# Outlook attention and a binarized depthwise convolution on eight cores: the logits' bias as a row of the matmul, evictions of two taps, and new orders of the engines

## The chip, the cores and the metric

The kernel runs on the 8 cores of one Trainium2 chip. The batch of 32 images is split over the cores, four images to each, and the cores don't exchange anything. The metric is the time of one execution on the device in microseconds (us), that of the slowest core.

## The reference

The input x has the shape (32, 56, 56, 96). Two residual layers follow each other:

```python
x = x + outlook(groupnorm(x), W_v, W_a, b_a, W_o, b_o)
x = x + depthwise3x3(groupnorm(x), sign(clip(w, -1, 1)))

def outlook(x, W_v, W_a, b_a, W_o, b_o):           # 12 heads of 8 channels, 3x3 taps, stride 2
    v = x @ W_v                                    # values at all 56x56 pixels
    a = mean_2x2(x) @ W_a + b_a                    # logits at 28x28 windows: 12 heads x 9 x 9
    a = softmax(a * 8 ** -0.5, over the last 9)
    out = a @ patches_3x3(v)                       # nine new pixels for each window and head
    return fold(out) @ W_o + b_o                   # overlapping windows are added up
```

The group norm has 32 groups of three channels. The logits' matrix W_a gives 972 numbers for each window, and b_a is one number for each of the 972.

## The kernel before

Channels lie on partitions, pixels in the free dimension. Each core has four images of its own. Image 0 is called SHARED: its heads are split over images 1 to 3 and ride there as lanes 96 to 127, so that the product stream below runs for three images on 128 lanes in place of four images on 96. Image number 4 in the tables is image 0's tail. Each image is cut into two halves (15 and 14 rows of 28 windows: 420 and 392 windows), and the halves are taken in the order (0,0), (1,0), (0,1), (1,1), (2,0), (2,1), (3,0), (3,1), image first.

For each half the steps are: pool 2x2 pixels (`pa`, columns, L579; `pb`, rows, L588); normalize the pooled pixels (`pnorm`, L626); nine matmuls of TensorE, one for each of the nine taps over which the softmax runs (`log`, L1184), each with 108 outputs (9 x 12 heads) on partitions; nine evictions from the matmul's bank (PSUM) to `att` (`logr`), which add the bias; then the softmax over the nine taps, which lie next to each other in `att[108, windows, 9]`: maximum (L1086), difference (`sub`, L596), exponential (L976 on ScalarE), sum (L1092), reciprocal (`inv`, L1098), its scaling (`up`, L981), multiplication (`mul`, L604); then the split of the result into two f16 parts, the rounded one (`high`, L635 and L637) and the rest (`low`, L613). The parts go by DMAs of SyncE's queue into `stack`, from which TensorE can spread them over lanes (`stack` L742 and L747, `xstack` L772 and L778 for the riders, which come by way of HBM: `stash`, L756). Maximum, sum and reciprocal run in thirds of a half (5 or 4 rows of windows: 1260 or 1008 numbers of `att`), `sub`, `mul` and `low` in thirds or, for the first two halves, in ninths (252 or 504 numbers). A `logr` reads one bank, 420 or 392 numbers next to each other, and writes to `att` with a step of nine numbers (36 bytes). It is an activation with a bias on ScalarE (L626) or a `tensor_scalar` addition on VectorE (L628). The first two halves use four banks of `bc`, which nothing else needs yet, and the later ones two banks called `side`, shared with all other matmuls of this kind.

The values are a matmul with W_v (L1192) and an eviction (`Vr`, L635 or L637). Then comes the product stream, 64 products for each of images 1 to 3. A product has three steps: `bcast` (L1208), in which TensorE spreads the weights of two terms over 128 lanes into a pair of banks of `bc`; `product` (L1111), in which VectorE multiplies these 2x392 weights by the value patches; and `add` (L1226), in which TensorE multiplies the two terms by W_o and adds them up in a bank (two matmuls, each in two passes of weights). For some products GpSimd adds the two terms first (`pre`, L885), and `add` is then one matmul. `yout` (L989) evicts a finished class of output pixels.

The convolution works on strips of eight rows: `ctr` (L1012, ScalarE) does the middle tap and `tap` (L1121, VectorE) the eight others, or GpSimd does them (`ptap` L892, with products `signed` of ScalarE, L1027), or TensorE (`conv`, L1253). Before it, the second group norm's statistics (`ga1`, `gb1`, `norm1`, L854 to L878) are made, and `rim` (L715, L718) normalizes the image. Strips are turned back by TensorE (`out`, L1165), evicted (`outr`, L1036) and stored. `warm` (L1274) are matmuls on zeros that nothing reads.

The order on each engine is written out by hand in five tables of text, SYNC, TENSOR, SCALAR, VECTOR and GPSIMD (L85 to L235): a step is `kind:image.half.piece`, each engine runs its table from left to right, and waits between engines are made from the tables (`after`). A step late on one engine holds all behind it on that engine. SYNC's `setup:0.0` loads the matrix of the groups (`grp`), `wa`, `ba`, the convolution's weights and `sel`; `setup:0.1` loads the weights that are needed later.

```python
scaled(engine, step, att[buffer(i, h)][:, 0:ROWS[h] * WIN, k], bank[0:QN, 0:ROWS[h] * WIN], None,
       ba[:, k:k + 1])                                  # logits: one eviction
after(pe, ("logr", *HALVES[(n - 4) // KK], (n - 4) % KK))   # a bank of bc is free again
sp.dma_start(grp[:, :], group).then_inc(group_in, DMAS)
for dst, src in ((wa[:, :, :, :], W_a), (ba[:, :], b_a), (wc, w_conv), (sel[:, :, :], select)):
```

## Time and profile before

| what | value |
|---|---|
| median of three runs | 501.83 us (501.5 to 504.63) |
| the profiled execution | 501.41 us |
| its span, first to last instruction of core 2, the slowest | 499.6 us |
| spans of the other cores | 494.6 to 498.6 us |
| TensorE's granted clock, mean of core 2 | 0.98 |

The trace is that of one execution, and times in it count from the first instruction of core 2. PE is TensorE, DVE is VectorE, ACT is ScalarE, POOL is GpSimd, SP is SyncE. "PEld" is the load of a matmul's weights, which runs beside the matmul before. A row of a group ends with the engine's idle time before the instruction and with what ended it. A name such as `att<-bc` says what is written and what is read; "x12" is a count of instructions.

### The profile page before, as it was taken

How to read it: one execution, taken by the hardware profiler on the slowest of the kernel's cores; microseconds unless marked ns; L12 is line 12 of the kernel's file. 1: busy time of each engine (PE TensorE's matmuls, PEld its weight loads, DVE VectorE, ACT ScalarE, POOL GpSimd, SP SyncE). 2: the span in 40 equal slices, each digit the busy share in tenths (PEclk: the TensorE clock that was granted, in tenths of full speed). 3: DMA queues.
4: the chain of work that ended last, by engine and by line, in shares of the span. 5: the costliest groups of instructions: out<-in, count | busy, mean ns of one | idle time of the engine just before them, and what ended most of it. 6: DMA issues, size and time to landing. Idle time of an engine off the chain costs nothing.

```text
span 499.6 us, 6214 instructions; the slowest of 8 cores (494.6 to 499.6 us)
## 1 busy us (share of the span) xinstructions
PE 461.7 (92%) x1906; PEld 258.1 (52%) x1906; DVE 442.5 (89%) x490; ACT 288.1 (58%) x462; POOL 378.6 (76%) x324
## 2 busy tenths in 40 slices
PE   5899897997998999999999989999999999999983
PEld 3765654553543455444554545555546554454542
DVE  4489996899896899999888999999999999985993
ACT  4789985991543775655655353416216533159884
POOL 5357995697779598589779989868757956727895
PEclk9899997999998999999999999999999999999997
DMA  7614374400378704205340065006810000000122
GB/s 159 190 31 113 98 196 109 114 28 0 65 86 115 114 6 101 52 0 50 60 97 1 1 101 135 28 0 99 159 25 14 14 16 28 16 0 14 56 69 83
DMA packets 23736, 33.00 MB, mean 66 GB/s; under 512 B 3368, under 2 KB 22112, under 8 KB 23672
## 3 DMA queue, kind: packets, MB, share of 16 engines
q1 hardware_dynamic: 23704, 32.62, 31.6%
q8 instruction: 15, 0.25, 0.2%
q14 instruction: 17, 0.14, 0.1%
HBM read 11.82 MB, written 9.49 MB: 43 GB/s over the span
## 4 chain that ended last, share of the span: by engine, by line
PE 52%; POOL 16%; DVE 11%; issue 9%; ACT 5%; DMA 4%; SPq 1%; POOLq 0%; ACTq 0%; DVEq 0%
PE acc L1226 24%; PE bc L1208 11%; POOL home L892 7%; PE side L1184 4%; DVE prod L1111 4%; PE side L1192 3%; POOL part L613 3%; PE acc L1224 3%; DMA part_stash<-part 3%; POOL att L604 2%; PE bc L1184 2%; PE acc L1274 2%; DVE top L1092 2%; PE side L1157 2%; POOL prod L885 2%
## 5 line engine op out<-in xcount | busy, mean ns | idle before, releaser
L1226 PE MATMUL acc<-prod,wo 128*128 128x392 f32 x524 | 196.2, 497 | 2.3 <-POOL prod L885 2.3
L1111 DVE TENSOR_TENSOR prod<-bc,VAL 128x784 f32<-128x784 f32 x192 | 180.2, 962 | 15.0 <-PE bc L1208 11.0
L885 POOL TENSOR_TENSOR prod<-prod 128x392 f32<-128x392 f32 x122 | 126.8, 1050 | 55.9 <-DVE prod L1111 55.7
L1226 PEld LDWEIGHTS acc<-prod,wo 128*128 128x128 f32 x524 | 96.3, 190 | 61.8 <-POOL prod L885 10.7
L1208 PE MATMUL bc<-stack,sel 128*128 128x392 f16 x432 | 100.6, 337 | 10.1 <-DVE prod L1111 9.0
L1208 PEld LDWEIGHTS bc<-stack,sel 128*128 128x128 f16 x432 | 39.7, 98 | 77.3 <-DVE prod L1111 30.0
L1121 DVE SCALAR_TENSOR_TENSOR strip<-XP,taps,strip 96x448 f32<-96x448 f32 x98 | 66.5, 678 | 7.2 <-ACT strip L1012 6.1
L613 POOL TENSOR_TENSOR part<-att,part 108x1260 f16<-108x1260 f32 (+3 forms) x24 | 62.9, 2633 | 6.7 <-ACT part L635 3.1
L626 ACT ACTIVATE att<-side,ba 108x392 f32<-108x392 f32 (+1 forms) x48 | 45.1, 981 | 28.6 <-PE side L1184 27.5
L892 POOL TENSOR_TENSOR home<-home,signed 96x448 f32<-96x448 f32 x48 | 54.9, 1146 | 7.5 <-ACT signed L1027 3.9
L604 POOL TENSOR_TENSOR att<-att,top 108x504 f32<-108x504 f32 (+3 forms) x28 | 47.3, 1705 | 8.2 <-ACT top L981 7.9
L596 POOL TENSOR_TENSOR att<-att,top 108x1260 f32<-108x1260 f32 (+3 forms) x29 | 52.1, 1813 | 1.1 <-DVE top L1086 1.1
L1184 PE MATMUL side<-pooled,wa 96*108 96x392 f32 (+1 forms) x108 | 46.6, 531 | 4.0 <-ACT att L626 3.2
L635 ACT ACTIVATE part<-att 108x1260 f16<-108x1260 f32 (+1 forms) x15 | 35.6, 2381 | 9.2 <-POOL att L604 8.6
L976 ACT ACTIVATE att<-att 108x1260 f32<-108x1260 f32 (+1 forms) x24 | 29.0, 1216 | 13.4 <-POOL att L596 12.0
L1086 DVE TENSOR_REDUCE top<-att 108x140 f32<-108x1260 f32 (+1 forms) x24 | 33.1, 1410 | 1.1 <-ACT att L626 1.1
L1092 DVE TENSOR_REDUCE top<-att 108x140 f32<-108x1260 f32 (+1 forms) x24 | 33.5, 1404 | 0.6 <-ACT att L976 0.6
L1274 PEld LDWEIGHTS acc<-idn 96*96 96x96 f32 x268 | 30.6, 172 | 5.5 <-issue 5.5
L1274 PE MATMUL acc<-idn 96*96 96x112 f32 x268 | 32.7, 270 | 0.0
L1192 PE MATMUL side<-XN,wv 96*96 96x392 f32 (+1 forms) x64 | 28.1, 542 | 2.1 <-DVE VAL L637 1.2
L1184 PEld LDWEIGHTS side<-pooled,wa 96*108 96x108 f32 x108 | 18.0, 181 | 19.5 <-ACT att L626 9.0
L1027 ACT ACTIVATE signed<-XP,taps 96x448 f32<-96x448 f32 x32 | 21.0, 662 | 12.1 <-POOL home L892 11.9
(119 smaller groups left out, 581.6 us busy)
## 6 DMA issues: line engine op xcount, KB each, us to landing
tok_in<-in_x SPq DMA_DIRECT2D x35, 168.0 KB, 3.7
stack<-part SPq DMA_DIRECT2D x18, 275.3 KB
out<-tok_out SPq DMA_DIRECT2D x28, 168.0 KB, 2.1
stack<-part SPq DMA_DIRECT2D x18, 256.9 KB
part_stash<-part SPq DMA_DIRECT2D x6, 275.3 KB
stack<-part_stash SPq DMA_DIRECT2D x6, 275.3 KB
part_stash<-part SPq DMA_DIRECT2D x6, 256.9 KB
stack<-part_stash SPq DMA_DIRECT2D x6, 256.9 KB
```

The source lines that it names most:

```text
L596: ins.tensor_tensor(att[b][:, c, :], att[b][:, c, :], over_taps(top[b][:, c]), ALU.subtract).then_inc(done(engine, step), 1)
L604: ins.tensor_tensor(att[b][:, c, :], att[b][:, c, :], over_taps(top[b][:, c]), ALU.mult).then_inc(done(engine, step), 1)
L613: ins.tensor_tensor(low, a4(i, h)[:, :, r], high, ALU.subtract).then_inc(done(engine, step), 1)
L626: ins = nc.scalar.activation(to, source, ACT.Identity, scale=1.0 if scale is None else scale, bias=bias)
L885: nc.gpsimd.tensor_tensor(p[:, 0, :], p[:, 0, :], p[:, 1, :], ALU.add).then_inc(done("gpsimd", ("pre",)), 1)
L892: nc.gpsimd.tensor_tensor(y, y, signed[:, pool_taps.index((i, part, n)) % 2, :, :], ALU.add).then_inc(done("gpsimd", ("ptap",)), 1)
L1111: nc.vector.tensor_tensor(prod[:, slot_no(i, g) % PRODUCTS, :, :].rearrange("c a (i j) -> c a i j", j=WIN), b, v, ALU.mult).then_inc(done( ...
L1121: nc.vector.scalar_tensor_tensor(home(i)[:, rows_of_strip(part), :] if last else y, around(i, part, t), sg[:, t:t + 1], y, ALU.mult, ALU.a ...
L1184: nc.tensor.matmul(bank[0:QN, 0:ROWS[h] * WIN], wa[:, k, :, :], pooled[:, 0:ROWS[h], :], start=True, stop=True).then_inc(done("tensor", (" ...
L1208: last = nc.tensor.matmul(banks(i, g)[0:LANES, a, 0:UNIT], sel[:, which, :], stack[h][:, qi, ki * TAPS + kj, si:si + HALF, sj:sj + WIN], s ...
L1226: last = nc.tensor.matmul(acc[0:LANES, 0:UNIT], wo[:, :], prod[:, slot_no(i, g) % PRODUCTS, a, :], start=False, stop=s == LAST[c] and a == ...
L1274: nc.tensor.matmul(bank[0:CH, 0:moving.shape[-1]], idn[0:CH, 0:CH], moving, start=True, stop=True).then_inc(done("tensor", ("warm",)), 1)
```

## The change

- **Bias.** `wa` gets a 97th row, loaded from b_a, `pooled` gets a 97th row of ones (one `memset` of VectorE at the start), and the logits' matmul contracts 97 rows in place of 96. The evictions become copies: an activation without a bias array on ScalarE, `tensor_copy` on VectorE. b_a is loaded in one row of 972 numbers in place of 108 rows of nine. TensorE's first `log` also waits for the memsets.
- **Two taps per eviction.** For the halves (0,0) and (1,0) a pair of neighbouring taps is evicted by one instruction: it reads two banks (2 KB apart) window by window, alternating between them, and writes two numbers next to each other, 840 in all, with a step of 36 bytes. Nine evictions become five, four pairs and a single. ScalarE has two pairs of (0,0) and all five instructions of (1,0), VectorE two pairs and the single of (0,0). A half now takes ten places in the round of the four banks, so that each pair stands in two neighbours.
- **New orders.** All five tables are new. Counts that move: `logr` on ScalarE 60 to 48, on VectorE 12 to 16; `mul` on VectorE 8 to 11, on GpSimd 28 to 19; `sub` on VectorE 7 to 6, on GpSimd 29 to 24; `low` on VectorE 12 to 10, on GpSimd 24 to 20; `high` on VectorE 9 to 7, on ScalarE 15 to 17; `Vr` on VectorE 10 to 9; `rim` on VectorE 5 to 4; `pre` on GpSimd 122 to 131; `pa` and `pb` of half (0,0), and one more `pb`, from VectorE to GpSimd; `warm` 151 to 174. The pieces of (1,0) are thirds in place of ninths. SYNC has `setup:0.0` ahead of three loads of image 1 and `setup:0.1` behind them.

The edits outside the tables:

```diff
-        wa = sb("wa", [CH, KK, KK, HEADS])
-        ba = sb("ba", [QN, KK])
+        wa = sb("wa", [CH + 1, KK, KK, HEADS])
...
-        pooled = sb("pooled", [CH, ROWS[0], WIN])
+        pooled = sb("pooled", [CH + 1, ROWS[0], WIN])
...
         def early_no(step):
-            return HALVES.index(step[1:3]) * KK + step[3]
+            return HALVES.index(step[1:3]) * (KK + 1) + step[3]
+
+        def taps_of(step):
+            _, i, h, k = step
+            return 2 if k < KK - 1 and ("logr", i, h, k + 1) not in DONE else 1
...
         def logits(eng, engine, step):
             _, i, h, k = step
-            if i == SHARED:
-                eng.wait_ge(weights_in, DMAS * N_W)
             after(eng, *passes("low", *half_before(i, h, 2)))
+            many = taps_of(step)
+            after(eng, *(("log", i, h, k + n) for n in range(many)))
+            n = ROWS[h] * WIN
+            if many == 2:
+                copied(engine, step, att[buffer(i, h)][:, 0:n, k:k + 2],
+                       bc[early_no(step) // 2 % 2][0:QN, :, 0:n].rearrange("q a n -> q n a"))
+                return
             bank = bank_of(eng, "log", i, h, k)
-            scaled(engine, step, att[buffer(i, h)][:, 0:ROWS[h] * WIN, k], bank[0:QN, 0:ROWS[h] * WIN], None,
-                   ba[:, k:k + 1])
+            copied(engine, step, att[buffer(i, h)][:, 0:n, k], bank[0:QN, 0:n])
...
-                    for dst, src in ((wa[:, :, :, :], W_a), (ba[:, :], b_a), (wc, w_conv), (sel[:, :, :], select)):
+                    for dst, src in ((wa[0:CH, :, :, :], W_a), (wa[CH:CH + 1, :, :, :], b_a), (wc, w_conv), (sel[:, :, :], select)):
...
+            nc.vector.memset(pooled[CH:CH + 1, :, :], 1.0).then_inc(pads_zero, 1)
...
                     if n >= 4:
-                        after(pe, ("logr", *HALVES[(n - 4) // KK], (n - 4) % KK))
+                        n_before = n - 4 if (n - 4) % (KK + 1) < KK else n - 8
+                        after(pe, evicted_by(*HALVES[n_before // (KK + 1)], n_before % (KK + 1)))
...
                     pe.wait_ge(weights_in, DMAS * N_W)
+                    pe.wait_ge(pads_zero, N_PADS)
```

and of the tables the start of SYNC:

```diff
-load:0.1 load:0.6 load:0.5 load:0.0 load:0.3 load:0.2 load:0.4 setup:0.1 load:1.1 load:1.6 load:1.5 setup:0.0
+load:0.1 load:0.6 load:0.0 load:0.5 load:0.4 load:0.3 load:0.2 setup:0.0 load:1.1 load:1.6 load:1.5 setup:0.1
```

Three places of VectorE's order follow, in each the old order first. The first is the end of the two first halves' softmax, before the first product. The lines after the change are L645 for a copy (L628, L637 before), L612 for `mul` (L604), L621 for `low` (L613), L596 for `pb` (L588), L1104 and L1110 for sum and `inv` (L1092, L1098).

```order
L1092 TENSOR_REDUCE top<-att 108x140 x2
L1098 RECIPROCAL top<-top 108x140 x2
L604 TENSOR_TENSOR att<-att,top 108x504
L628 TENSOR_SCALAR att<-side,ba 108x392
L637 CAST part<-att 108x9x5x28 x2
L613 TENSOR_TENSOR part<-att,part 108x9x2x28 x4
L613 TENSOR_TENSOR part<-att,part 108x9x28
L613 TENSOR_TENSOR part<-att,part 108x9x2x28
```

```order
L1104 TENSOR_REDUCE top<-att 108x140
L1110 RECIPROCAL top<-top 108x140
L612 TENSOR_TENSOR att<-att,top 108x1260 x2
L645 COPY att<-side 108x392
L645 CAST part<-att 108x9x5x28 x2
L645 COPY att<-side 108x392
L621 TENSOR_TENSOR part<-att,part 108x9x5x28 x3
```

Behind the sums stood one `mul` of 504 numbers, and now two of 1260; six small `low` became three of 1260; a second eviction came in.

The second place is in the product stream, from the last product of image 1 to the sixth of image 2 (L1111 is `product` before, L1123 after; L1098 is the maximum after).

```order
L1111 TENSOR_TENSOR prod<-bc,VAL 128x784 x3
L1092 TENSOR_REDUCE top<-att 108x140
L1098 RECIPROCAL top<-top 108x140 x2
L1111 TENSOR_TENSOR prod<-bc,VAL 128x784
L604 TENSOR_TENSOR att<-att,top 108x1260
L1111 TENSOR_TENSOR prod<-bc,VAL 128x784 x3
```

```order
L1123 TENSOR_TENSOR prod<-bc,VAL 128x784 x2
L612 TENSOR_TENSOR att<-att,top 108x1008
L1123 TENSOR_TENSOR prod<-bc,VAL 128x784
L1104 TENSOR_REDUCE top<-att 108x140
L1123 TENSOR_TENSOR prod<-bc,VAL 128x784
L1110 RECIPROCAL top<-top 108x140
L1123 TENSOR_TENSOR prod<-bc,VAL 128x784
L645 COPY att<-side 108x420
L612 TENSOR_TENSOR att<-att,top 108x1260
L645 CAST part<-att 108x9x5x28
L1123 TENSOR_TENSOR prod<-bc,VAL 128x784 x2
```

Between these products one `mul` became two, and an eviction and a cast came in.

The third place is the end of the stream: the last product, the convolution's taps (L1121 before, L1133 after), and the two `rim` of image 3 (L718 before, L729 after).

```order
L1111 TENSOR_TENSOR prod<-bc,VAL 128x784
L1121 SCALAR_TENSOR_TENSOR strip<-XP,taps,strip 96x448 x4
L1121 SCALAR_TENSOR_TENSOR home<-XP,taps,strip 96x448
L1121 SCALAR_TENSOR_TENSOR strip<-XP,taps,strip 96x448 x7
L1121 SCALAR_TENSOR_TENSOR home<-XP,taps,strip 96x448
L718 TENSOR_SCALAR XP<-home,stats 96x28x56 x2
```

```order
L1123 TENSOR_TENSOR prod<-bc,VAL 128x784
L1133 SCALAR_TENSOR_TENSOR strip<-XP,taps,strip 96x448 x4
L1133 SCALAR_TENSOR_TENSOR home<-XP,taps,strip 96x448
L1133 SCALAR_TENSOR_TENSOR strip<-XP,taps,strip 96x448 x7
L1133 SCALAR_TENSOR_TENSOR home<-XP,taps,strip 96x448
L1133 SCALAR_TENSOR_TENSOR strip<-XP,taps,strip 96x448 x7
L1133 SCALAR_TENSOR_TENSOR home<-XP,taps,strip 96x448
L729 TENSOR_SCALAR XP<-home,stats 96x28x56 x2
```

Thirteen taps stood between the last product and `rim:3.0`, and now 21.

## Rows read from the trace of the kernel before

**Rows 1.** Part 1 of the page: busy time and instructions of each engine.

```profile
PE 461.7 (92%) x1906; PEld 258.1 (52%) x1906; DVE 442.5 (89%) x490; ACT 288.1 (58%) x462; POOL 378.6 (76%) x324
```

**Rows 2.** Stretches: length, busy time (instructions) of each engine, clock, DMA, GB/s.

```profile
30.70:84.80 54.10, 47.73 (x286) 32.18 (x285) 52.35 (x50) 47.49 (x77) 47.14 (x42) 0.96 0.44 116
101.00:173.10 72.10, 65.71 (x231) 34.49 (x229) 62.46 (x56) 37.84 (x55) 59.42 (x31) 0.98 0.48 69
173.10:291.70 118.60, 115.20 (x411) 60.38 (x411) 113.83 (x109) 68.34 (x83) 101.28 (x73) 1.00 0.23 42
291.70:438.10 146.40, 142.53 (x574) 78.16 (x573) 142.36 (x182) 56.09 (x101) 107.54 (x102) 1.00 0.27 52
```

**Rows 3.** Waits, whole run: engine and its waits, total us, count, longest.

```profile
PEld bc L1208 <- DVE prod L1111: 30.0, 55, 2.2
...
DVE prod L1111 <- PE bc L1208: 11.0, 12, 2.5
```

**Rows 4.** The chain that ended last: start us, us, what.

```profile
22.82 6.63 PE bc L1184 x18
...
183.55 2.63 PE acc L1226 x8
```

**Rows 5.** Timeline, start to first products: TensorE, VectorE, SyncE (start us, us, what).

```profile
13.97 0.33 PE L1176 MATMUL side<-sums,grp 96*96 96x7 f32 x2 [1.46 <-DMA grp<-group]
...
80.25 4.56 DVE L613 TENSOR_TENSOR part<-att,part 108x504 f16<-108x504 f32 x4 [1.74 <-ACT part L635]
...
86.49 1.57 SPq L742 DMA_DIRECT2D stack<-part  x1
```

**Rows 6.** Groups by line and form: logit evictions, exponentials (busy us, mean ns).

```profile
L976 ACT ACTIVATE att<-att 108x1260 f32<-108x1260 f32 x20 | 24.9, 1251 | 9.1 <-POOL att L596 9.0
...
L626 ACT ACTIVATE att<-bc,ba 108x420 f32<-108x420 f32 x12 | 10.9, 1005 | 2.8 <-PE bc L1184 2.8
...
L628 DVE TENSOR_SCALAR att<-side,ba 108x392 f32<-108x392 f32 x6 | 5.6, 926 | 0.8 <-PE side L1184 0.6 <-POOL part L613 0.2
```

**Rows 7.** Groups by line and form, VectorE: softmax steps and a value eviction.

```profile
L1092 DVE TENSOR_REDUCE top<-att 108x140 f32<-108x1260 f32 x20 | 28.8, 1447 | 0.4 <-ACT att L976 0.4
...
L1098 DVE RECIPROCAL top<-top 108x140 f32<-108x140 f32 x20 | 19.9, 1006 | 0.0
...
L613 DVE TENSOR_TENSOR part<-att,part 108x504 f16<-108x504 f32 x8 | 11.5, 1456 | 1.7 <-ACT part L635 1.7
L604 DVE TENSOR_TENSOR att<-att,top 108x1260 f32<-108x1260 f32 x4 | 11.0, 2748 | 0.0
...
L613 DVE TENSOR_TENSOR part<-att,part 108x1260 f16<-108x1260 f32 x2 | 5.5, 2735 | 0.2 <-DMA part_stash<-part 0.2
...
L596 DVE TENSOR_TENSOR att<-att,top 108x1008 f32<-108x1008 f32 x1 | 4.1, 4066 | 0.0
...
L637 DVE COPY VAL<-side 96x448 f32<-96x448 f32 x5 | 3.0, 599 | 0.0
L596 DVE TENSOR_TENSOR att<-att,top 108x504 f32<-108x504 f32 x4 | 2.9, 752 | 0.0
```

**Rows 8.** Timeline, VectorE and GpSimd: two multiplications by 1/sum, GpSimd's beside the second.

```profile
170.30 1.45 DVE L604 TENSOR_TENSOR att<-att,top 108x1260 f32<-108x1260 f32 x1
...
239.20 3.48 DVE L604 TENSOR_TENSOR att<-att,top 108x1260 f32<-108x1260 f32 x1
...
238.96 2.38 POOL L604 TENSOR_TENSOR att<-att,top 108x1260 f32<-108x1260 f32 x1
```

**Rows 9.** Timeline after the last product: VectorE's taps and rims, GpSimd's taps.

```profile
442.43 5.01 DVE L1121 SCALAR_TENSOR_TENSOR strip<-XP,taps,strip 96x448 f32<-96x448 f32 x7 [0.85 <-ACT strip L1012]
...
448.41 2.10 DVE L718 TENSOR_SCALAR XP<-home,stats 96x1568 f32<-96x1568 f32 x2 [0.26 <-POOL stats L856]
...
451.99 6.24 POOL L892 TENSOR_TENSOR home<-home,signed 96x448 f32<-96x448 f32 x5 [1.43 <-ACT signed L1027]
...
464.70 30.72 POOL L892 TENSOR_TENSOR home<-home,signed 96x448 f32<-96x448 f32 x24
```

282 lines of the change are left out of this document (141 added, 141 removed).

## The prediction

> **What bounds the kernel now.** I read the busy times first, then the same by stretches. TensorE is busy 92% of the span and VectorE 89%, GpSimd 76%, ScalarE 58% [rows 1], so an edit that only spares ScalarE is worth little unless something waits for it. The stretches [rows 2] are the two first halves' softmax (31 to 85 us), the first 32 products (101 to 173), the stream while later halves' softmax runs in it (173 to 292), and the stream with the convolution's taps (292 to 438). In the first of these VectorE is busy 52.35 of 54.10 us; in the last two 113.83 of 118.60 and 142.36 of 146.40, and TensorE is 3.40 and 3.87 us from full there. Neither is bound alone. The waits name the side that is late more often: TensorE's weight loads waited 30.0 us for `product`, VectorE's `product` 11.0 us for `bcast` [rows 3]. So I take VectorE as the tighter one, and every added VectorE microsecond in the stream counts about half.
>
> Between 101 and 173 us VectorE has 72.10 - 62.46 = 9.6 us idle [rows 2], so the stretch isn't set by it, and what the change adds there (three evictions at about 0.93, some sums, less two casts; +2 net) I count at 0 (-3 to +4, the way of the riders' parts through HBM being the same).
>
> **1. Start and softmax of the first halves.** The group matrix is loaded earlier. TensorE waited 1.46 us for it [rows 5]; behind the wait stand filler matmuls and statistics, so I take half, -0.7.
>
> Evictions: TensorE needs 6.63 us for the 18 passes of nine taps [rows 4], and the last eviction can only follow them. Half (0,0) gains nothing from pairs. Their price isn't in the trace. A single of 420 with its step of 36 bytes takes 1.005 us on ScalarE [rows 6]; two are 2.01, the upper bound. An exponential of 1260 contiguous numbers takes 1.251 us, 840 would be 0.83, the lower bound. A pair writes two neighbours and then steps on, which is between the two forms, so I take the middle, 1.4. For (1,0) that is ScalarE's 4 x 1.4 + 1.0 = 6.6 in place of eight singles, 8.0, but ScalarE isn't what ends this stage: VectorE is. A pair also needs two matmuls before it starts and frees two of four banks at once. I count both at 0; the bounds are 4 x (2.01 - 0.83) = 4.7 us between them, a gain of 2 at most after the maxima's own queue.
>
> The writes of single taps bear this out: 420 numbers at 1005 ns are 2.4 ns each, contiguous ones 1.0 [rows 6]. The Trainium skill (SBUF — State Buffer, Specifications (TRN2)) says that a line of 16 bytes wants at least two hits for full bandwidth; by that, with which these rows agree, a pair would be near 0.9 as an estimate. The Trainium skill (PSUM — Partial Sum Buffer, Specifications (TRN2)) gives lines of 8 bytes there and warns, for matmuls, of patterns that aren't contiguous; a pair reads two banks in turn, and if that held for its reads it would be nearer 2.0. No row shows which.
>
> VectorE's list up to the end of `low` of (1,0), by [rows 7]: `low` loses eight of 504 numbers and a smaller one, 8 x 1.456 + 0.7 = 12.35, and gets three of 1260 and one of 504, 3 x 2.735 + 1.456 = 9.66: -2.7. `mul` keeps four small ones and gets two of 1260, 2 x 2.748 = +5.5. `sub` loses three small ones, 3 x 0.75, and gets two of 1260, which by 0.752 for 504 are 1.88 each: +1.5. Two value evictions leave, 2 x 0.60 = -1.2. Sum +3.1. `low` of (1,0) ended at 80.25 + 4.56 = 84.8, and the second six transfers into `stack` were issued only from 86.49 [rows 5], since the queue was still on the first six: 1.7 us of cover. Term: +3.1 - 0.7 - 1.7 = **+0.7**, with bounds -4 (pairs at their low price, GpSimd relieved of its small pieces) and +5.8 (below).
>
> The rest of the start I count at nothing. The row of ones is one small `memset` ahead of VectorE's first taps, and TensorE's new wait for it stands at the first `log`, with only matmuls of the same half behind it, at 22.82 us [rows 4], when the memset is long over. The pooling of (0,0) moves to GpSimd, where it takes its place ahead of the statistics that the same half needs; without the cover of TensorE's own wait it would delay `log` by about a tap's time on GpSimd, 1.28 (below). Casts that go to ScalarE and the 23 more filler matmuls lie in idle time.
>
> **2. Stream, 173 to 292 us.** VectorE gets two more `mul` (one of 1260, one of 1008: 2.75 + 2.2), two more `low` of 1260 (5.47), three evictions (2.8), a tap (0.7), a pooling addition (about a tap's 0.7): 14.6. It gives up a `sub` (4.07), a maximum and a sum (1.45 each, taking the sum's row for both), two `inv` (2.0), half of the pair of `rim` (2.10 / 2) [rows 7, 9]: 10.0. Net +4.6, into 4.8 us of idle time. TensorE saves one of two matmuls for each product that GpSimd adds up beforehand: eight passes take 2.63 us [rows 4], a matmul has two, so 0.66 each; five more of these fall here, -3.3, into its 3.4 us. If VectorE's idle time can be filled the term is 0 or -3.3; if none can, +4.6. Each idle piece stands where a weight spread was late, and TensorE has less to do, so I take half: **+2.3** (-3.3 to +7.5).
>
> **3. Stream, 292 to 438 us.** VectorE loses nine taps (9 x 0.72, 6.5) and a `mul` (2.75), and gets a `low` (2.2), a `sub` (1.9 to 4.07), an eviction (0.6), a maximum, a sum and an `inv` (3.9): between -0.7 and +1.5. TensorE saves three matmuls, 2.0. GpSimd has 38.9 us idle and takes three more additions. Term **-0.5** (-2 to +3).
>
> **4. After the last product.** Before, 13 taps stand ahead of `rim:3.0`, which begins at 448.41; GpSimd's first tap, which needs it, begins at 451.99, and its 32 taps run to 464.70 + 30.72 = 495.4 [rows 9], 4.2 us before the end of the span. Now eight more taps stand ahead: 8 x 5.01 / 7 = 5.7, less the 0.26 that `rim` waited for statistics, so GpSimd starts 5.5 later. Its 32 taps took 43.4 us with waits for ScalarE and image 4's statistics between; at the 1.28 of the last 24 (30.72 / 24) they are 41.0, and the statistics have moved ahead. Term 5.5 - 2.4 = **+3.1** (0 if ScalarE's lead and other engines make up all of it, +5.5 if GpSimd's taps wait as before).
>
> Sum: 0.7 + 0 + 2.3 - 0.5 + 3.1 = +5.6 on the profiled execution's own 501.41 (span 499.6 and 1.8 around it), which is 0.4 under the median: **507.0 us**, by itself 503.5 to 511.
>
> **Rivals.** *TensorE sets the pace (faster).* Over the stream nine matmuls leave, 9 x 0.66 = 5.9, and VectorE's additions fall into its idle 4.8 and 9.6. The start adds the whole 1.46, and pairs at their low price 2 of their 4.7. With the tail's +3.1: 501.4 - 5.9 - 1.5 - 2.0 + 3.1 = 495.1 (492 to 498.5). For it: TensorE's 92%, its 115.20 of 118.60. Against it: 30.0 us of waits for `product` against 11.0. It decides once VectorE's added work in 173 to 292 stays under 4.8 us and none of it stands directly ahead of a product.
>
> *All hidden.* Ends at 501.4 (498 to 503.5): VectorE's +4.6 fits 4.8 of idle time, and GpSimd's later taps are made up.
>
> *VectorE's two-input steps cost what they cost beside GpSimd (slower).* A `mul` of 1260 took 1.45 us at 170.30, and 3.48 at 239.20, where GpSimd's own began at 238.96 [rows 8]; the mean 2.748 mixes the two. Seven two-input pieces of 1260 come in ahead of the first product, (3.48 - 2.75) x 7 = 5.1 more, so 5.8 there; four come in between 173 and 292, 2.9 more, and nothing hides: 7.5. Sum 5.8 + 7.5 - 0.5 + 3.1: 517.3. Against it: GpSimd has fewer of these pieces left (`mul` 28 to 19).
>
> The Trainium skill (SBUF — State Buffer, Who interferes with whom) says that a VectorE instruction with two SBUF inputs contends with a GpSimd one that reads SBUF, and that who comes later can be blocked in full; the two rows agree, and by it alone every such piece beside one of GpSimd's costs the 3.48, which is the 517.3.
>
> *Pairs don't pay.* At 2.01 each nothing is saved on ScalarE; no term of the sum changes, since they are counted at 0.
>
> **How the numbers follow.** Forecast 0.44, TensorE's pace 0.24, all hidden 0.20, two-input steps 0.12. A measurement of this kernel tells about 1% (5 us) from no change. Faster by more: 0.16 of the 0.24 and 0.04 of the second, 0.20. Slower by more (over 506.8): 0.26 of the forecast's 0.44, and 0.12: 0.38. Within: 0.42. The range 494 to 515 leaves out a third of the first rival and most of the third.
>
> **What would show it.** Right: `rim:3.0` begins some 16 us after the last product in place of 10; VectorE is fuller than 96% between the products 1.32 and 2.32, which take 119 to 124 us; a pair costs 0.83 to 2.01. Wrong: that stretch under 117 us (TensorE's pace), GpSimd's first tap less than 3 us later after the last product, the first product (product 1.0, at 101 us) before 99 or after 106, or `mul` of 1260 at 3.4 and more throughout.

## The result and the profile after

| | before | after |
|---|---|---|
| median | 501.70 us (501.5 to 504.63, 4 runs) | 519.58 us (518.54 to 520.03, 4 runs) |
| after / before | | 1.0339, 95% interval 1.0298 to 1.038 |
| the profiled execution, its span | 501.41, 499.6 us | 520.03, 518.3 us |

The change makes the kernel 3.4% slower. The forecast was 507.0 us with a range of 494 to 515, so the time lies outside the range. Medians and ratios, here and below, leave out six executions of 528 to 551 us in which four of the eight cores ran at a granted clock of 0.84 to 0.91.

Part 1 of the page of the kernel after, to be read against [rows 1]:

```profile
PE 470.5 (91%) x1934; PEld 266.2 (51%) x1934; DVE 454.7 (88%) x488; ACT 281.9 (54%) x455; POOL 366.4 (71%) x317
```

VectorE is busy 12 us longer with two instructions fewer; GpSimd is busy 12 us less. The stretches of the same core (length, busy time and count of PE, PEld, DVE, ACT, POOL, then clock, DMA share, GB/s), cut at the same events as [rows 2], with the end added:

```profile
31.10:98.30 67.20, 56.32 (x322) 39.24 (x321) 57.73 (x45) 46.62 (x78) 30.45 (x30) 0.87 0.37 98
110.80:183.90 73.10, 65.77 (x226) 34.34 (x225) 67.94 (x59) 39.11 (x53) 58.94 (x31) 0.95 0.42 64
183.90:304.90 121.00, 115.19 (x399) 60.26 (x398) 116.02 (x113) 63.21 (x80) 100.28 (x73) 0.96 0.24 43
304.90:451.70 146.80, 141.54 (x565) 76.02 (x564) 141.76 (x178) 55.53 (x98) 112.85 (x106) 1.00 0.25 50
451.70:518.30 66.60, 55.59 (x241) 30.67 (x239) 49.90 (x74) 48.83 (x91) 39.60 (x44) 0.92 0.15 44
```

The loss is at both ends of the program. The softmax of the first halves took 54.10 us [rows 2] and now takes 67.20: VectorE's busy time there grew by 5.38 us and its idle time from 1.75 to 9.47. The long middle barely moved. The waits between TensorE and VectorE around the products, too, are what they were, 30.3 and 11.7 us against the 30.0 and 11.0 of [rows 3]:

```profile
PEld bc L1221 <- DVE prod L1123: 30.3, 48, 5.0
...
DVE prod L1123 <- PE bc L1221: 11.7, 17, 2.5
```

For the runs that follow I took five stretches from each trace: from the first instruction to the start of product 1.0, from there to the start of 1.32, of 2.32 and of 3.63 (the last one), and from that to the end of the span. Each is the median of the eight cores; a column need not add up to the last. The slowest core alone, core 2 before and core 4 after, stands in the last two rows.

| kernel | product 1.0 | to 1.32 | to 2.32 | to 3.63 | to the end | span |
|---|---|---|---|---|---|---|
| before | 101.2 | 69.8 | 118.6 | 145.4 | 62.5 | 497.4 |
| after | 108.1 | 72.0 | 119.8 | 145.9 | 67.6 | 513.0 |
| before, slowest core | 101.0 | 72.1 | 118.6 | 145.4 | 62.5 | 499.6 |
| after, slowest core | 110.8 | 73.1 | 121.0 | 145.8 | 67.6 | 518.3 |

**Where the start went.** Core 4 of the kernel after, timeline of ScalarE, VectorE and GpSimd (start us, us, what, idle time before and its releaser):

```profile
45.05 1.11 ACT L643 ACTIVATE att<-bc 108x840 f32<-108x840 f32 x1 [1.21 <-PE bc L1197]
47.21 1.11 ACT L643 ACTIVATE att<-bc 108x840 f32<-108x840 f32 x1 [1.06 <-PE bc L1197]
48.19 0.51 ACT L992 ACTIVATE top<-top 108x140 f32<-108x140 f32 x2
```

```profile
43.50 0.97 DVE L1110 RECIPROCAL top<-top 108x140 f32<-108x140 f32 x1
48.52 2.73 DVE L612 TENSOR_TENSOR att<-att,top 108x504 f32<-108x504 f32 x3 [4.05 <-ACT top L992]
...
61.84 6.96 DVE L604 TENSOR_TENSOR att<-att,top 108x1260 f32<-108x1260 f32 x1
```

```profile
59.51 2.37 POOL L604 TENSOR_TENSOR att<-att,top 108x1260 f32<-108x1260 f32 x1
61.85 1.63 POOL L612 TENSOR_TENSOR att<-att,top 108x252 f32<-108x252 f32 x2
63.45 4.02 POOL L621 TENSOR_TENSOR part<-att,part 108x504 f16<-108x504 f32 x3
```

Three things happen. First, ScalarE's scaling of the reciprocals of (0,0) (`up:0.0.0` and `up:0.0.1`, L992) now stands in its table behind the first two pair evictions of (1,0). VectorE's reciprocals are done at 44.47, but ScalarE is waiting for TensorE's matmuls of the next half, so the scaling comes at 48.19 and VectorE stands idle for 4.05 us. (That wait differs by core with TensorE's granted clock in 35 to 45 us: 1.93 us on the two cores where it stayed at 1.00, 3.0 on the four at 0.83, 4.05 and 4.23 on the two at 0.66.) Second, VectorE's `sub:1.0.6` starts at 61.84, while GpSimd is in a run of six two-input pieces that ends at 67.47. VectorE's instruction takes 6.96 us, of which only the last 1.33 come after GpSimd's run. The next `sub` of the same size took 1.46. On seven of the eight cores it is so. On core 2, where VectorE's record and that of GpSimd's next piece start 0.02 us apart (0.01 on core 4), it goes the other way:

```profile
59.57 2.85 DVE L604 TENSOR_TENSOR att<-att,top 108x1260 f32<-108x1260 f32 x2
```

```profile
59.55 4.38 POOL L612 TENSOR_TENSOR att<-att,top 108x252 f32<-108x252 f32 x2
```

Here both `sub` together take 2.85 us, GpSimd's two `mul` take 4.38 in place of 1.63, and the first product starts at 103.7 in place of 107.5 to 111.7 on the others.

Third, and first in time, VectorE's `sub:0.0.0` is held in the same way. It takes 0.67 us on every core before and 2.32 or 2.33 on every core after. The value eviction behind it comes late, and TensorE, which waits for it, stands idle for 2.3 us on every core. VectorE before the change (two `sub` in one row), then TensorE and VectorE of core 4 after it:

```profile
33.96 1.26 DVE L596 TENSOR_TENSOR att<-att,top 108x504 f32<-108x504 f32 x2
```

```profile
37.29 0.48 PE L1189 MATMUL side<-squares,grp 96*96 96x2 f32 x2 [2.35 <-DVE VAL L645]
...
34.39 2.32 DVE L604 TENSOR_TENSOR att<-att,top 108x504 f32<-108x504 f32 x1
```

Around that idle time, at 36.5 to 38.8 us, the granted clock falls from 1.00 to 0.50, from the upper level (2.4 GHz) to the lower (1.2), on six of the eight cores, for 3.4 or 6.9 us. Before the change it stays at 1.00 from 19 to 79 us on all eight. The first product starts at 107.5 and 107.8 on the two cores without that fall and at 110.8 and 111.7 on the two with the longer one. So the clock seems a part of the slowest core's loss, but not all of it.

**Two more of these in the stream.** Core 4 again, VectorE's `mul:0.1.3` and `low:3.0.6`, and what GpSimd did beside each:

```profile
127.54 5.78 DVE L612 TENSOR_TENSOR att<-att,top 108x1008 f32<-108x1008 f32 x1
...
282.37 6.81 DVE L621 TENSOR_TENSOR part<-att,part 108x1260 f16<-108x1260 f32 x1
```

```profile
125.68 2.36 POOL L604 TENSOR_TENSOR att<-att,top 108x1260 f32<-108x1260 f32 x1
128.01 1.93 POOL L612 TENSOR_TENSOR att<-att,top 108x1008 f32<-108x1008 f32 x1
129.90 2.35 POOL L604 TENSOR_TENSOR att<-att,top 108x1260 f32<-108x1260 f32 x1
...
282.69 1.15 POOL L903 TENSOR_TENSOR home<-home,signed 96x448 f32<-96x448 f32 x1
283.78 3.23 POOL L621 TENSOR_TENSOR part<-att,part 108x1260 f16<-108x1260 f32 x1
```

GpSimd's runs end at 132.25 and 287.01, and VectorE's instructions at 133.32 and 289.18: 1.07 and 2.17 later, about what such a piece takes alone (three `low` of 1260 at 91.27 on this core took 7.03, 2.34 each). Here VectorE waited through the rest of GpSimd's run, not through one instruction of it. That isn't always so. For every two-input softmax piece of VectorE that starts inside a GpSimd instruction I counted the GpSimd instructions that end before it does. On core 4 it is one for 12 of 17 pieces, and two, three, three, three and six for the others. In the kernel before (core 2) it is one for 17 of 21, two for two, and none for the two `sub` of 0.67 us shown above, beside which GpSimd's piece was the one that waited. Wherever it is one or more, VectorE ends its own time after the last of these ends. A piece of the usual kind, VectorE and GpSimd:

```profile
147.78 2.45 DVE L621 TENSOR_TENSOR part<-att,part 108x1260 f16<-108x1260 f32 x1
```

```profile
147.98 4.43 POOL L612 TENSOR_TENSOR att<-att,top 108x1260 f32<-108x1260 f32 x1
```

VectorE loses a quarter of a microsecond here, and GpSimd's `mul`, which takes 2.4 elsewhere, is held for 2. So the change met three long blocks (6.96, 5.78, 6.81), where the slowest core before had none over 4.07.

**Where the end went.** VectorE's taps and `rim:3.0`, then GpSimd's last statistics and taps, to be read against [rows 9]:

```profile
455.97 5.01 DVE L1133 SCALAR_TENSOR_TENSOR strip<-XP,taps,strip 96x448 f32<-96x448 f32 x7 [0.85 <-ACT strip L1023]
...
462.55 5.01 DVE L1133 SCALAR_TENSOR_TENSOR strip<-XP,taps,strip 96x448 f32<-96x448 f32 x7 [0.85 <-ACT strip L1023]
...
468.36 2.10 DVE L729 TENSOR_SCALAR XP<-home,stats 96x1568 f32<-96x1568 f32 x2
```

```profile
471.78 0.19 POOL L865 TENSOR_TENSOR stats<-numbers,stats 96x1 f32<-96x1 f32 x1 [8.06 <-ACT spill L965]
...
472.82 14.29 POOL L903 TENSOR_TENSOR home<-home,signed 96x448 f32<-96x448 f32 x11
...
487.75 26.34 POOL L903 TENSOR_TENSOR home<-home,signed 96x448 f32<-96x448 f32 x21
```

`rim:3.0` begins 16.8 us after the last product's end (451.6), where it was 10.3 (448.41 against 438.1). GpSimd's first tap begins 21.2 after it in place of 13.9, and its chain of 32 taps takes 41.3 in place of 43.4. So the end is 7.3 - 2.1 = 5.2 longer, and the table shows 5.1.

### The profile page after: what moved, and what is told of

Read it like the earlier page. It is cut to its first block, busy times and chain, and to the rows that moved or that the text cites. A ratio compares the mean times of both kernels' runs of the same rounds, so it can differ in the third digit from the quotient of the medians.

```text
span 518.3 us, 6270 instructions; the slowest of 8 cores (506.5 to 518.3 us)
## 1 busy us (share of the span) xinstructions
PE 470.5 (91%) x1934; PEld 266.2 (51%) x1934; DVE 454.7 (88%) x488; ACT 281.9 (54%) x455; POOL 366.4 (71%) x317
## 4 chain that ended last, share of the span: by engine, by line
PE 58%; DVE 15%; issue 9%; POOL 8%; ACT 4%; DMA 3%; SPq 2%; POOLq 0%; DVEq 0%; ACTq 0%
PE acc L1239 23%; PE bc L1221 10%; PE side L1197 5%; DVE prod L1123 5%; POOL home L903 5%; PE side L1205 4%; PE acc L1237 3%; PE acc L1287 2%; PE side L1170 2%; PE bc L1266 2%; DVE att L604 2%; PE bc L1197 2%; DVE top L1098 2%; DVE top L1104 2%; DMA stack<-part 1%
## 5 line engine op out<-in xcount | busy, mean ns | idle before, releaser
L1239 PE MATMUL acc<-prod,wo 128*128 128x392 f32 x506 | 192.4, 504 | 1.1 <-POOL prod L896 0.9
L1123 DVE TENSOR_TENSOR prod<-bc,VAL 128x784 f32<-128x784 f32 x192 | 180.6, 962 | 13.5 <-PE bc L1221 11.7
L896 POOL TENSOR_TENSOR prod<-prod 128x392 f32<-128x392 f32 x131 | 137.3, 1064 | 49.3 <-DVE prod L1123 48.7
L1133 DVE SCALAR_TENSOR_TENSOR strip<-XP,taps,strip 96x448 f32<-96x448 f32 x98 | 66.6, 679 | 6.1 <-ACT strip L1023 4.9
L621 POOL TENSOR_TENSOR part<-att,part 108x1260 f16<-108x1260 f32 (+3 forms) x20 | 49.9, 2509 | 15.6 <-ACT part L643 13.2
L643 ACT ACTIVATE att<-side 108x392 f32<-108x392 f32 (+1 forms) x41 | 35.6, 902 | 40.2 <-PE side L1197 39.9
L612 POOL TENSOR_TENSOR att<-att,top 108x1260 f32<-108x1260 f32 (+3 forms) x19 | 39.7, 2093 | 15.2 <-ACT top L992 15.0
L643 ACT ACTIVATE part<-att 108x1260 f16<-108x1260 f32 (+1 forms) x17 | 41.1, 2426 | 14.6 <-DVE att L612 5.7
L604 POOL TENSOR_TENSOR att<-att,top 108x1260 f32<-108x1260 f32 (+3 forms) x24 | 46.6, 1957 | 2.7 <-DVE top L1098 2.6
L1197 PE MATMUL side<-pooled,wa 97*108 97x392 f32 (+1 forms) x108 | 44.2, 513 | 1.9 <-ACT pooled L634 0.7
L1287 PEld LDWEIGHTS acc<-idn 96*96 96x96 f32 x286 | 34.5, 183 | 5.1 <-issue 5.1
L1098 DVE TENSOR_REDUCE top<-att 108x140 f32<-108x1260 f32 (+1 forms) x24 | 33.2, 1405 | 1.2 <-ACT att L643 1.2
L1104 DVE TENSOR_REDUCE top<-att 108x140 f32<-108x1260 f32 (+1 forms) x24 | 33.5, 1402 | 0.0
L1170 PE MATMUL side<-idn,tok_in 112*96 112x112 f32 x140 | 23.2, 307 | 6.9 <-DMA tok_in<-in_x 6.3
L621 DVE TENSOR_TENSOR part<-att,part 108x1260 f16<-108x1260 f32 (+1 forms) x10 | 28.4, 2855 | 0.0
```

The costliest lines, as they stand in the source:

```text
L604: ins.tensor_tensor(att[b][:, c, :], att[b][:, c, :], over_taps(top[b][:, c]), ALU.subtract).then_inc(done(engine, step), 1)
L621: ins.tensor_tensor(low, a4(i, h)[:, :, r], high, ALU.subtract).then_inc(done(engine, step), 1)
L643: ins = nc.scalar.activation(to, source, ACT.Identity)
L896: nc.gpsimd.tensor_tensor(p[:, 0, :], p[:, 0, :], p[:, 1, :], ALU.add).then_inc(done("gpsimd", ("pre",)), 1)
L1123: nc.vector.tensor_tensor(prod[:, slot_no(i, g) % PRODUCTS, :, :].rearrange("c a (i j) -> c a i j", j=WIN), b, v, ALU.mult).then_inc(done( ...
L1133: nc.vector.scalar_tensor_tensor(home(i)[:, rows_of_strip(part), :] if last else y, around(i, part, t), sg[:, t:t + 1], y, ALU.mult, ALU.a ...
```

## The experiments

All times are medians; a ratio is to the kernel before, with its 95% interval. "Singles" are evictions of one tap, as before.

**Parts of the change under the old orders.** My theory was that the first halves' new order holds the loss, and the end the rest; the rivals were the row of ones, the pairs, and the earlier load of the group matrix. Four kernels have the code of after with the five tables of before, where each names the pairs that it uses:

```diff
# e1_bias_row: no pairs        # e2_pairs_old_order: pairs in (0,0) and (1,0)
# e13_pairs_first_half: pairs in (0,0)    # e14_pairs_second_half: pairs in (1,0)
-... logr:1.0.0 ... logr:1.0.1 ... logr:1.0.2 ...      (SCALAR, one tap each)
+... logr:1.0.0 ... logr:1.0.2 ...                      (two taps each)
-... log:1.0.0 log:1.0.2 log:1.0.1 ...                  (TENSOR)
+... log:1.0.0 log:1.0.1 log:1.0.2 ...
```

> The new code for the bias (97th row, evictions as copies) with the five old tables, so every eviction takes one tap. Theory A (the loss of 3.4% is in the new orders: blocked VectorE steps, a late scaling on ScalarE, eight more taps ahead of the last rim): this runs as before, 498 to 503 us. Rival B (the new form of the logits costs: 97 rows, copies): 505 us or more, and the 18 passes of the first half's logits take more than 6.9 us.

> As the first, with two taps per eviction in halves (0,0) and (1,0), all other steps in the old order. Theory A: 497 to 503 us, the maximum of (1,0) within 2 us of the old 52.1. Rival B (pairs hold the banks, or wait for two matmuls): the maximum of (1,0) 3 us later or more and 505 us or more.

> Old orders, two taps per eviction in half (0,0) alone. If the cost of 0.8% comes from (0,0): 505 to 508 us, first product near 104. If it comes from (1,0): 501 to 503.5, first product at 101.

> Old orders, two taps per eviction in half (1,0) alone. If the cost comes from (1,0): 505 to 508 us; if from (0,0): 501 to 503.5. If each brings about half: both near 504 to 505.

e1: 502.40 us, 0.9993 (0.9981 to 1.0005). The row of ones and the plain copies cost nothing and bring nothing that these intervals show. e2: 507.22, 1.0083 (1.005 to 1.0116). e13: 505.77, 1.0058 (1.0028 to 1.0088). e14: 502.67, 0.9992 (0.9972 to 1.0012). So under the old orders the pairs of (1,0) are free, and those of (0,0) cost 0.6 to 0.8%. Groups by form (count, busy us, mean ns), first the pairs in after, then singles as copies in e1:

```profile
L643 ACT ACTIVATE att<-bc 108x840 f32<-108x840 f32 x6 | 6.7, 1116 | 6.2 <-PE bc L1197 6.2
...
L645 DVE COPY att<-bc 108x840 f32<-108x840 f32 x2 | 2.2, 1101 | 1.9 <-PE bc L1197 1.9
```

```profile
L647 ACT ACTIVATE att<-bc 108x420 f32<-108x420 f32 x12 | 10.3, 950 | 3.1 <-PE bc L1201 3.0
...
L649 DVE COPY att<-bc 108x420 f32<-108x420 f32 x6 | 5.3, 911 | 2.4 <-PE bc L1201 2.4
```

A pair takes 1.10 to 1.12 us, little more than one single. The cost in (0,0) isn't the instruction. It goes with the held `sub:0.0.0`: where (0,0) has singles under the old orders (before, e1, e14) that piece takes 0.67 us on every core, and with pairs (e2, e13) 2.2 on every core, TensorE waits 2.3 us for the value eviction behind it, and the clock falls at 36.8 to 42.7 us on 15 of the 16 cores. The two `sub` of e1, then those of e13 with TensorE's wait:

```profile
34.98 1.26 DVE L608 TENSOR_TENSOR att<-att,top 108x504 f32<-108x504 f32 x2
```

```profile
33.92 2.80 DVE L607 TENSOR_TENSOR att<-att,top 108x504 f32<-108x504 f32 x2
...
38.62 1.73 PE L1173 MATMUL side<-idn,tok_in 112*96 112x112 f32 x8 [2.31 <-DVE VAL L648]
```

Under the new orders the piece is held with pairs and with singles alike (2.3 us on every core of after and e15), which fits that pairs cost nothing more there. No run takes this one block away by itself, so the chain is read from the traces and not tested. Here are the stretches 35 to 45 and 65 to 75 us (busy PE, PEld, DVE, ACT, POOL, clock), first of e1, then of e13:

```profile
35.00:45.00 10.00, 9.07 (x57) 6.34 (x56) 9.99 (x11) 9.37 (x19) 8.65 (x12) 1.00 0.19 53
65.00:75.00 10.00, 9.62 (x51) 5.58 (x49) 10.00 (x11) 8.56 (x17) 9.43 (x10) 1.00 0.76 203
```

```profile
35.00:45.00 10.00, 7.69 (x43) 6.50 (x42) 10.00 (x11) 6.84 (x14) 6.06 (x10) 0.66 0.12 35
65.00:75.00 10.00, 9.86 (x51) 8.28 (x51) 8.87 (x10) 6.94 (x12) 8.28 (x8) 0.66 0.57 172
```

With the pairs of (0,0) the granted clock is at its upper level (2.4 GHz) for part of each stretch only, and otherwise at 1.2. TensorE had been busy 9.07 of the 10 us in e1 and 7.69 in e13. In the second stretch as many matmuls (51) take 9.86 us in place of 9.62. On four cores of e13 the clock is at the lower level in two stretches of 6.8 us before 75 us, and the first product starts at 107.3 to 109.0; on the other four there is only one such stretch, of 3.4 us, and it starts at 103.5 to 105.2. In e1 there is none, and it starts at 100.5 to 102.0. Since 3.4 us at half the clock can cost at most half of them, 1.7, the clock doesn't explain all of the 0.6%. One theory was that the 14 filler matmuls between the second image's statistics and the next values were in the way at the lower clock:

```diff
# TENSOR, e11: on e2
-gb0:2 warm:0.82-87 in:3.0 warm:0.88-95 V:0.1.0
+gb0:2 in:3.0 V:0.1.0
```

> Two taps per eviction in the old orders (the second run) without the 14 filler steps between gb0:2 and the values of (0,1), which took 5.7 us at a granted clock of 0.69 there against 3.1 at full. Theory E (the pairs cost nothing themselves; the values of (0,1), and behind them ScalarE's scaling, waited for fillers at half the clock): first product 2 to 4 us earlier than in that run, 501 to 505 us. Rival B (the pairs cost by the banks; fillers are harmless or needed): 506 us or more.

508.2 us, 1.0098 (1.0072 to 1.0123). The theory falls: without them it is no faster than e2.

The group matrix, loaded ahead of three loads of image 1, under e1's orders:

```diff
-load:0.4 setup:0.1 load:1.1 load:1.6 load:1.5 setup:0.0
+load:0.4 setup:0.0 load:1.1 load:1.6 load:1.5 setup:0.1
```

> Old orders, single evictions, with the two groups of weight loads exchanged alone. By the prediction's term: TensorE's wait of 1.46 us for the group matrix is gone and the time 0.5 to 1 us lower, 501.0 to 502.2. Rival: fillers and the later loads of image 1 take it back, within 0.5 us of the first run (502.4), or up to 2 us slower.

502.31, 0.9989 (0.9969 to 1.0009): worth nothing that shows, though TensorE's wait for the matrix (0 to 1.91 us by core before) is gone on all eight cores.

**Pairs under the new orders.** Each pair is taken apart into two singles, in the kernel after and nothing else:

```diff
-logr:1.0.0 logr:1.0.2 up:0.0.0-1
+logr:1.0.0 logr:1.0.1 logr:1.0.2 logr:1.0.3 up:0.0.0-1
```

> The changed kernel with its pairs taken apart into single evictions next to each other, no repair. If the pairs have a share in the loss, by waiting for two matmuls and holding ScalarE's scaling behind them: 512 to 517 us. If all of it is the orders: 518 to 522, as singles take ScalarE 0.75 us longer for each pair, which delays the scaling still more.

519.75 us, 1.033 (1.0296 to 1.0365), the same as after. The pairs have no share in the 3.4% that these intervals can show; the new orders have it.

**The start.** First the two `sub` of (1,0) go from VectorE to GpSimd, so that they can't meet GpSimd's run:

```diff
-VECTOR: max:1.0.1 sub:1.0.6 sub:1.0.3 sum:1.0.2
+VECTOR: max:1.0.1 sum:1.0.2
-GPSIMD: sub:1.0.0 mul:0.0.8
+GPSIMD: sub:1.0.0 sub:1.0.6 sub:1.0.3 mul:0.0.8
```

> The changed kernel with VectorE's two subtractions of (1,0) moved to GpSimd, behind its own, so that VectorE has no two-input step while GpSimd runs its chain of small ones. Theory A: VectorE loses the 7.0 us instruction; first product at 103 to 105 us in place of 108 to 111 on the seven cores that had it, 513 to 516 us. Rival C (the block is off the path, the transfers into the stack set the first product): first product unchanged, 518 to 521 us.

517.92 us, 1.0294 (1.0263 to 1.0325). The first product comes at 106.1 in place of 108.1, two microseconds of some seven. The block isn't gone: it fell on VectorE's next two-input piece, `mul:0.0.6` of 504 numbers, which takes 5.74 to 5.77 us on all eight cores (0.67 on core 4 of after), and VectorE waits 3.6 us for ScalarE ahead of it, since GpSimd now does the `sub`. Core 0, VectorE and the end of GpSimd's run:

```profile
64.53 5.76 DVE L611 TENSOR_TENSOR att<-att,top 108x504 f32<-108x504 f32 x1
```

```profile
65.70 4.06 POOL L620 TENSOR_TENSOR part<-att,part 108x504 f16<-108x504 f32 x3
```

The other edit moves ScalarE's scaling ahead of the two pairs:

```diff
-logr:1.0.0 logr:1.0.2 up:0.0.0-1 Vr:0.0.1
+up:0.0.0-1 logr:1.0.0 logr:1.0.2 Vr:0.0.1
```

> The changed kernel with ScalarE's first two scalings of 1/sum ahead of the evictions of (1,0), as in the old order. Theory A: VectorE's wait of 2 to 4 us for the scaling is gone, the first multiplication begins near 45 us, 515 to 518 us. Rival C (VectorE and GpSimd have slack there, as the maximum of (1,0) waits for its evictions at 53 us anyway): within 1 us of the changed kernel.

512.56 us, 1.0195 (1.0169 to 1.0221): 7.0 us of the 17.9, by two words in a table. The first product is at 102.1. On core 3 of this run the scaling is done early, VectorE doesn't wait for it, and it comes to its `sub` at another moment of GpSimd's run. VectorE, then GpSimd:

```profile
42.37 1.79 DVE L612 TENSOR_TENSOR att<-att,top 108x504 f32<-108x504 f32 x3
...
58.45 1.84 DVE L604 TENSOR_TENSOR att<-att,top 108x1260 f32<-108x1260 f32 x1
```

```profile
54.99 2.37 POOL L604 TENSOR_TENSOR att<-att,top 108x1260 f32<-108x1260 f32 x1 [1.33 <-DVE top L1098]
57.33 1.63 POOL L612 TENSOR_TENSOR att<-att,top 108x252 f32<-108x252 f32 x2
58.93 6.57 POOL L621 TENSOR_TENSOR part<-att,part 108x504 f16<-108x504 f32 x3
```

The two still meet. But VectorE's piece now starts 3.46 us behind the start of GpSimd's `sub`, in place of 2.3, inside the second `mul`; it is let through at that one's end, and GpSimd's three `low` are held instead (6.57 in place of 4.03). So it is on all eight cores: VectorE's two `sub` take 1.83 and 2.66 us. The 6.96 us thus hung on the moment at which VectorE came, and the late scaling had set that moment.

**The blocks in the stream.** On top of e4, GpSimd's own `low` one place later, so that it no longer stands beside VectorE's (e5); and VectorE's `mul:0.1.3` given to GpSimd (e6):

```diff
-GPSIMD: low:3.0.3 pre:2.25 ptap:1.2.3
+GPSIMD: pre:2.25 low:3.0.3 ptap:1.2.3
...
-VECTOR: product:1.9 mul:0.1.3 product:1.10
+VECTOR: product:1.9 product:1.10
-GPSIMD: low:0.1.0 sub:1.1.6
+GPSIMD: low:0.1.0 mul:0.1.3 sub:1.1.6
```

> The run before it (scalings early) with one GpSimd step moved: its rest-of-split piece low:3.0.3 behind one more product addition, so that GpSimd waits for a product while VectorE does low:3.0.6. Theory A (VectorE's two-input steps stand still while GpSimd's follow each other): that VectorE step falls from 6.8 us to 2.4 to 3.6, the stretch between products 2.16 and 2.32 from 34 us to 27 to 31, the time from 512.6 to 506 to 510 us. Rival C (the step is long by itself, or the stretch is held by TensorE's clock alone): the step stays above 5 us and the time within 1.5 us of 512.6.

> The run with the scalings early, with the other long step (VectorE's mul:0.1.3, 5.8 us for 1008 numbers) given to GpSimd. Theory A: the step's block of 4.5 us on VectorE is gone; product 1.32 comes 2 to 4 us earlier; of the time 0 to 4 us, as that stretch has idle time: 508 to 512.6. Rival C: product 1.32 unchanged or later, since the riders' parts through HBM set it, and the time 511 to 515.

e5: 511.91 us, 1.0187 (1.0146 to 1.0227). The instruction and the stretch did what was expected, 6.8 to 2.6 us on seven cores (3.7 on one) and 119.2 to 116.5 between the products, but the whole did not: the median core's span is 2.4 us shorter, the slowest's 1.7, and the measured time is not told apart from e4's. Core 0 of e5, VectorE and GpSimd:

```profile
277.42 2.62 DVE L621 TENSOR_TENSOR part<-att,part 108x1260 f16<-108x1260 f32 x1
```

```profile
277.73 3.28 POOL L903 TENSOR_TENSOR home<-home,signed 96x448 f32<-96x448 f32 x1
```

GpSimd's tap, which takes 1.15 elsewhere, came 0.3 us later and was held for 2.1 us: here it is GpSimd, coming second, that pays. e6: 510.69, 1.0134 (1.0065 to 1.0203), an interval too wide to be told apart from e4; product 1.32 comes at 172.3 in place of 176.3. Both edits together, on e4:

> The changed kernel with three repairs: scalings early, low:3.0.3 behind a product addition, mul:0.1.3 on GpSimd. Theory A (blocked two-input steps): no VectorE step of 1260 above 4 us but in the first halves, 504 to 509 us; what is left over the old time is the end, 4 to 5 us. Rival C: 510 to 513, as with one repair each.

508.16 us, 1.0113 (1.0051 to 1.0175). Now the stretches up to the product 2.32 are together those of before (103.2, 69.4, 116.5: 289.1 against 289.6), the first 2.0 us longer and the third 2.1 shorter, and what is left is behind it. These are read from an execution of 512.65 us. In it `sub:0.0.0` is still held; the four cores with a granted clock of 0.66 in 35 to 45 us start the first product at 104.1 to 105.3, the others at 101.4 to 102.2. The kernel of e10 with singles:

> The same three repairs as the second of this call, with each pair taken apart into two single evictions on the same engine, next to each other. If pairs are worth their 1.11 us against 1.86 for two singles: 2 to 5 us slower than with pairs (506 to 514). If the matmuls and banks set the pace of the logits: within 2 us of it.

506.24, 1.0065 (1.004 to 1.009), not told apart from e10.

**The end.** Eight taps that after has behind the last product went into the stream, with the strip centre that they need moved behind `yout:3.1.2` on ScalarE, on e4 (e7) and on e10 (e8):

```diff
-VECTOR: product:3.63 tap:2.4.3-7 tap:2.5.0-7 tap:2.6.0-7 rim:3.0-1
+VECTOR: ... (eight taps more between product:3.35 and product:3.63) ... product:3.63 tap:2.5.3-7 tap:2.6.0-7 rim:3.0-1
```

> The run with the scalings early, with eight taps moved from behind the last product to between products 3.35 and 3.63, so that 13 stand ahead of rim:3.0 again. Theory A (the tail waits for the rim, the stream has room): the rim begins some 11 us after the last product in place of 16 to 17, the last product 0 to 3 us later, the time 3 to 5 us less: 507 to 510. Rival D (VectorE is the bound of that stretch): the last product 5 to 6 us later and the time the same, 511 to 514.

> All four repairs of the order together: scalings early, low:3.0.3 apart, mul:0.1.3 on GpSimd, eight taps back in the stream. Theory A: the gains add up, 500 to 506 us, as before or up to 1% slower. Rival D: 508 us or more, the rest being VectorE's and TensorE's added work.

530.02 us, 1.0536 (1.0499 to 1.0574), and 524.12, 1.0429 (1.0373 to 1.0485). A failed edit: the stretch up to 3.63 grew to 162.4 and 163.8 us, since VectorE now waits inside the stream for a strip centre that ScalarE makes only after its own waits for TensorE. One row of e7:

```profile
446.11 0.68 DVE L1133 SCALAR_TENSOR_TENSOR strip<-XP,taps,strip 96x448 f32<-96x448 f32 x1 [5.15 <-ACT strip L1023]
```

These two say nothing on the end. The opposite, on e1: the last eight taps of the old stream moved behind its last product:

```diff
-VECTOR: tap:2.4.3-7 tap:2.5.0-2 (between product:3.51 and product:3.63)
+VECTOR: product:3.63 tap:2.4.3-7 tap:2.5.0-7 tap:2.6.0-7 rim:3.0-1
-SCALAR: ctr:2.5 outr:2.4 ... rout:3.1.3
+SCALAR: rout:3.1.3 ctr:2.5 outr:2.4
-TENSOR: bcast:3.61 out:2.4 ... ga1:3
+TENSOR: bcast:3.61 ... ga1:3 out:2.4
```

> The old orders and single evictions (as the first run) with one edit of the end: the last eight taps of the stream stand behind the last product, so 21 are ahead of rim:3.0. Theory A (the eight taps cost the end 5 us, and the stream gives back little): last product 0 to 2 us earlier, from it to the end 66 to 68 us in place of 62.5, 505 to 508 us. Rival D (VectorE is the bound of the stream, so its time only moves): last product 5 to 6 us earlier, the time within 1 us of 502.

516.06 us, 1.0254 (1.0224 to 1.0284). The end grew by 12.4 us, to 74.9, more than in after, since ScalarE's order behind the product wasn't made for it: GpSimd's first eight taps run from 460.95 to 477.09, most of them after a wait for `signed`. And the stream got only 0.7 us shorter (145.4 to 144.7), though VectorE had eight taps of 0.7 us fewer in it. So in that stretch VectorE's busy time isn't what sets the pace.

At last, e10 with the new orders up to the product 2.32 and the old orders of all engines from there on (e17), and the same with singles (e18, in which `sub:3.1.0` on GpSimd and `exp:3.1.0` on ScalarE also stand a step earlier):

```diff
 VECTOR: product:2.29 max:3.1.0 product:2.30 max:3.1.1
-product:2.31-32 sub:3.1.0 product:2.33 ... tap:2.4.3-7 tap:2.5.0-7 tap:2.6.0-7 rim:3.0-1
+max:3.1.2 sum:3.1.0 product:2.31 inv:3.1.0 product:2.32-33 ... tap:2.5.3-7 tap:2.6.0-7 rim:3.0-1
```

> The three repairs of the run before it (scaling early, low apart, mul on GpSimd) with the new orders up to product 2.32, and from there on the old orders of all five engines. Theory: what was left of the loss, +5.2 us by the medians of 508.16 against 502.97, lies in the stretches behind that product and belongs to the orders there, +1.5 up to the last product and +5.1 behind it; so these two stretches are 145.4 and 62.5 again and the whole comes to 501 to 503, no slower than before. Rival: the end inherits its lateness from what the new orders leave undone ahead of product 2.32 (taps, additions, transfers): the two stretches stay over 146.5 and 66, and the whole over 506.

> The same splice with single evictions in both first halves. If the pairs of (0,0) cost under the new orders what they cost under the old ones (0.6 to 0.8%), the whole is 3 to 4 us under the run with pairs, 497 to 499, and faster than the kernel before; if pairs and singles are worth the same there, as the repaired kernel with singles suggested, it is within 1.5 us of it.

e17: 507.45 us, 1.0091 (1.006 to 1.0121). e18: 507.70, 1.0089 (1.0064 to 1.0113). The stretches were as expected, 145.9 and 62.5 us in e17, so the 5.1 us of the end belong to the new orders there and aren't inherited from what stands ahead. The whole was not: it missed 501 to 503, because the seam that I cut costs 6 us just ahead of the product 2.32 (122.5 us from 1.32, in place of 116.5). VectorE and GpSimd of e17 there:

```profile
293.16 1.47 DVE L1105 TENSOR_REDUCE top<-att 108x140 f32<-108x1260 f32 x1 [2.26 <-ACT att L988]
```

```profile
289.48 2.37 POOL L605 TENSOR_TENSOR att<-att,top 108x1260 f32<-108x1260 f32 x1
```

GpSimd comes to the `sub` of the last half at 289.48, and the sum that the old order has ahead of the product 2.31 waits for the exponential behind it. e18 is within the 1.5 us of e17 that were expected if pairs are worth nothing, and its stretch with the seam is 1.3 us shorter (121.2). None of the kernels beats the one before.

The medians of the eight cores of the runs that carry the argument:

| kernel | product 1.0 | to 1.32 | to 2.32 | to 3.63 | to the end |
|---|---|---|---|---|---|
| e1, old orders | 101.1 | 71.9 | 118.6 | 145.4 | 62.4 |
| e13, pairs in (0,0) | 106.2 | 70.4 | 118.5 | 145.4 | 62.7 |
| e15, after with singles | 108.6 | 73.7 | 119.5 | 146.1 | 67.5 |
| e4, scaling early | 102.1 | 74.3 | 119.2 | 146.1 | 67.6 |
| e5, e4 and `low` apart | 102.3 | 74.3 | 116.5 | 146.7 | 67.5 |
| e10, e5 and `mul` on GpSimd | 103.2 | 69.4 | 116.5 | 146.9 | 67.6 |
| e17, e10 with the old end | 102.1 | 69.9 | 122.5 | 145.9 | 62.5 |

## Why the prediction was wrong

It said 507.0 us, by a sum of +5.6; the profiled executions differ by 18.6 (520.03 against 501.41). On the slowest cores the five stretches give +9.8, +1.0, +2.4, +0.4 and +5.1, 18.7 together.

**1, the start: +0.7 (-4 to +5.8) was forecast, +9.8 measured** (+6.9 by the medians of the cores). This is the step that failed, and outside its own bounds. Three of its sentences did:
- The working went through VectorE's list alone. It set the ScalarE side at nothing ("ScalarE isn't what ends this stage") and didn't look where `up:0.0.0` had moved in ScalarE's order. Moving it back alone brought 7.0 us (e4), with the block of the next point in it. The rule for it stood in the front of this document: a step late on one engine holds all behind it.
- The two `sub` of 1260 were taken at 1.88 each, scaled from 504 numbers, with up to 3.48 - 2.75 more for a piece beside one of GpSimd's. One took 6.96, since it was held until six GpSimd instructions had ended. In e4, 1.2 us later in the same run of GpSimd, it took 1.84; in e3, without it, the next piece was held. The price hung on the place and the moment, and a mean over all pieces of the form couldn't show it. `sub:0.0.0`, which the sum left at its old price, went from 0.67 to 2.32.
- The pairs were counted at 0. For (1,0) that is right, for (0,0) it isn't under the old orders (+0.6%), where they go with the held `sub:0.0.0`. In the new orders it is again nothing (e15, e12, e18).

The gain of 0.7 for the group matrix didn't show (e16). The row of ones at nothing was right (e1).

**101 to 173 us: 0 (-3 to +4) was forecast; +1.0** on the slowest core and +2.2 by the medians. Within the bounds, and made of one instruction: without `mul:0.1.3` on VectorE the stretch is 69.4 to 69.9.

**2, 173 to 292 us: +2.3 (-3.3 to +7.5) was forecast; +2.4** on the slowest core, +1.2 by the medians. The size was right and the reason wasn't. I had VectorE's 4.6 us half in its idle time. With one block taken out (e5, e10) the stretch is 2.1 us shorter than before, toward the -3.3 of the rival in which TensorE sets the pace; the 6.8 us of one `low` turned this gain into a loss.

**3, 292 to 438 us: -0.5 (-2 to +3) was forecast; +0.4 to +0.5.** The base of it, that every VectorE microsecond in the stream counts about half, didn't hold where it was tried: 5.7 us less moved the stretch by 0.7 (e9).

**4, after the last product: +3.1 (0 to +5.5) was forecast; +5.1.** The mechanism was right: `rim:3.0` at 16.8 us after the last product ("some 16 us"), and the chain of taps 41.3 (41.0 in the working). GpSimd's start was mis-sized: 7.3 us later in place of 5.5. `rim` has one more wait of 0.85 for a strip centre ahead of it, and the first tap starts 2.36 us after the end of `rim:3.0`'s two halves (470.46) in place of 1.48, since the statistics of image 4 that were moved ahead of it wait for ScalarE until 471.78. What I had counted only as a gain was a wait as well. That the end belongs to the orders there, e17 shows.

**The rivals.** *Two-input steps* gave 517.3 and had the right side and mechanism, but not the places: it spread 0.73 us over each of eleven pieces, where three pieces were held for 4.5 to 5.5 us each and most others hardly. It also left out the late scaling, the first `sub` with the clock behind it, and 2.0 of the 5.1 us at the end, so its nearness to 519.58 is partly luck. I gave it 0.12 because GpSimd has fewer such pieces left; that argument was wrong, since the number of pieces says nothing on where they meet. *TensorE sets the pace* showed itself in the one stretch named above. *All hidden* fell with the start. *Pairs don't pay*: its condition (2.01 each) failed, as a pair costs 1.1 us and saves 0.8 on ScalarE; but nothing of that reaches the end.

**What would show it.** The first product after 106 was named as a sign of an error, and it came at 110.8. VectorE was 95.9% full between the products 1.32 and 2.32, which was to be over 96%; the 121.0 us was in the 119 to 124; a pair's 1.10 to 1.12 was in 0.83 to 2.01.

## What to carry to other kernels

When an order is moved, follow the small step between two engines first: for each instruction that waits on another engine, look up what now stands ahead of its producer there, and what that in turn waits for. Two words in ScalarE's order were worth 7.0 us; a sum over some twenty instructions of VectorE, worked out step by step, didn't see it.

Price a VectorE instruction with two SBUF inputs beside GpSimd by its place, not by its mean: alone, held through one GpSimd instruction, or now and then through a whole run of them. Look for the longest such piece of a trace first; moving it, or GpSimd's run, took it away in e5 and e6, and in e3 put it on the next such piece, so look again after the move.

A cheaper instruction is worth what waits for it. The pair was 40% cheaper than two singles and brought nothing.

## What the runs showed of the hardware

- A two-input VectorE piece that started inside a GpSimd instruction, and was the one held, ended its own time (1.33 us for 1260 numbers of `sub`, 2.2 for `low`) after a GpSimd instruction's end, most often the first, but five times of 17 a later one, up to the sixth: 6.96 us for what took 1.46 alone. GpSimd's, coming second, was held in the same way (two `mul` 4.38 us in place of 1.63, a tap 3.28 in place of 1.15). The Trainium skill (SBUF — State Buffer, Who interferes with whom) describes the port pair that the two engines share as an exclusive lock; these rows agree that one of the two is held in full. It isn't always who comes later that is held: up to five GpSimd instructions that started behind VectorE's went ahead of it. What decides whether the lock changes hands between two GpSimd instructions stays open: the long blocks began 0.04, 0.50 and 0.38 us before the end of a GpSimd instruction, and pieces that began 0.24, 0.44 and, in e4, 0.51 before one were let through at it.
- With starts 0.04 us apart or less it differed by core who was held, seven cores against one. The blocks at 127.54 and 282.37 stood on all eight cores (5.54 to 5.78 and 6.79 to 6.84 us).
- Eviction of 840 numbers as neighbours in pairs, from two banks in turn, took 1.10 to 1.12 us; 420 numbers with the same step of 36 bytes 0.91 to 0.95, and with a bias array on ScalarE 1.005 [rows 6]. The estimate of near 0.9 by the Trainium skill (SBUF — State Buffer, Specifications (TRN2)) was much nearer than the 2.0; the warning for PSUM, which is for matmuls, didn't show itself in these reads.
- The granted clock fell at 36 to 45 us only in kernels in which TensorE had stood idle for 2.3 us just there: with the old orders and singles, on none of the 24 cores of before, e1 and e14; with the pairs of (0,0), on 15 of the 16 of e2 and e13; under the new orders on six of eight with pairs and on three of eight with singles (e15). Why it fell on some of these cores and not on others, with the same wait, stays open, and so does how much of the 0.6% it makes.
